# Routing gates: exponential with the negated maximum as bias, and the sum taken by the pick

### Which function is being tuned?

```python
# one gate, as L1_cond has it; the others differ in scale and number of experts
topw, topi = jax.lax.top_k(logits, TOP_K)
weights = jax.nn.softmax(topw, axis=-1)
gates = jnp.sum(jax.nn.one_hot(topi, E) * weights[..., None], axis=-2)
h = jnp.einsum('btd,erd->bter', x, A)
lora_out = jnp.einsum('bter,bte,eor->bto', h, gates, B)
...
x = x + _L0_ffn_ref(_L0_cond_ref(x, ...), ...)
x = x + _L1_ffn_ref(_L1_cond_ref(x, ...), ...)
```

### What does the change do?

The maximum is written negated and becomes the bias of the exponential, which reads the logits themselves. As the bias is one value for each partition, there is one ACTIVATE for each tile instead of one for the group. The pick is likewise one instruction for each tile, and writes the row's sum through its accumulator output. The subtraction and the separate sum are gone, and with the sum one step of the generator, so that one count of steps is 6 instead of 7.

```diff
@@ exps
-                act.wait_ge(shifted_ready, exps_done[0])
-                n = len(tiles)
-                nc.scalar.activation(expd[:, slot, 0:n, 0:e], shifted[:, slot, 0:n, 0:e],
-                                     ACT.Exp).then_inc(exp_ready, 1)
+                act.wait_ge(top_ready, exps_done[0])
+                for k in range(len(tiles)):
+                    last = nc.scalar.activation(expd[:, slot, k, 0:e], logits[:, slot, k, 0:e], ACT.Exp,
+                                                bias=neg_top[:, slot, k:k + 1])
+                last.then_inc(exp_ready, 1)
@@ gate
-                topped = count(nc.vector.tensor_reduce(top[:, slot, 0:n], lg, axis=AX_X, op=ALU.max))
+                nc.vector.tensor_reduce(neg_top[:, slot, 0:n], lg, axis=AX_X, op=ALU.max,
+                                        negate=True).then_inc(top_ready, 1)
                 at = count(nc.vector.tensor_tensor(ah, lg.unsqueeze(2).to_broadcast([P, n, e, e]),
                                                    lg.unsqueeze(3).to_broadcast([P, n, e, e]), ALU.subtract))
-                dve.wait_ge(dve_step, topped)
-                nc.vector.tensor_tensor(sh, lg, top[:, slot, 0:n].unsqueeze(2).to_broadcast([P, n, e]),
-                                        ALU.subtract).then_inc(shifted_ready, 1)
                 yield
...
-                at = count(nc.vector.scalar_tensor_tensor(out=pk, in0=rank[:, slot, 0:n, 0:e], scalar=TOP_K, in1=ex,
-                                                          op0=ALU.is_lt, op1=ALU.mult))
+                for k in range(n):
+                    at = count(nc.vector.scalar_tensor_tensor(
+                        out=pk[:, k, :], in0=rank[:, slot, k, 0:e], scalar=TOP_K, in1=expd[:, slot, k, 0:e],
+                        op0=ALU.is_lt, op1=ALU.mult, accum_out=total[:, slot, k:k + 1]))
                 yield
                 dve.wait_ge(dve_step, at)
-                at = count(nc.vector.reduce_sum(tot, pk, axis=AX_X))
-                yield
-                dve.wait_ge(dve_step, at)
-                at = count(nc.vector.reciprocal(inv[:, slot, 0:n], tot))
+                at = count(nc.vector.reciprocal(inv[:, slot, 0:n], total[:, slot, 0:n]))
@@ order on VectorE
-            run(mid2, 7)
+            run(mid2, 6)
             interleave(mid2, last2)
```

More of the change, by code:

```diff
@@ L139, in adaln_ffn_two_layers @@
         logits = sb("logits", [P, 2, HALF, E])
-        top = sb("top", [P, 2, HALF])
-        shifted = sb("shifted", [P, 2, HALF, E])
+        neg_top = sb("neg_top", [P, 2, HALF])
         expd = sb("expd", [P, 2, HALF, E])
@@ L185, in adaln_ffn_two_layers @@
         xT_ready = sem("xT_ready")
-        shifted_ready = sem("shifted_ready")
+        top_ready = sem("top_ready")
         exp_ready = sem("exp_ready")
@@ L509, in gate @@
                 bf = before[:, slot, 0:n, 0:e, 0:e]
-                sh = shifted[:, slot, 0:n, 0:e]
-                ex = expd[:, slot, 0:n, 0:e]
                 pk = picked[:, slot, 0:n, 0:e]
-                tot = total[:, slot, 0:n]
                 banks = [(k, cbank[tiles[k] // TPB][:, 0:TPB * w].rearrange("p (t n) -> p t n", n=w))
```

### What does the profiler show before the change?

The page is one execution under the profiler, slowest core; times in us unless marked ns, Lnnn a source line. Parts: engine busy times, 40 slices in busy tenths (PEclk is TensorE's granted clock), DMA queues, the critical chain, the costliest instruction groups (busy, mean ns, idle before and its releaser), DMA issues.

```text
span 70.0 us, 1169 instructions
## 1 busy us (share of the span) xinstructions
PE 64.8 (93%) x422; PEld 59.1 (84%) x422; DVE 46.6 (67%) x146; ACT 25.2 (36%) x55; POOL 16.8 (24%) x26
## 2 busy tenths in 40 slices
PE   1999999999999999999999999999999999999900
PEld 1999999997999998897879999788999989898400
DVE  3100499799569698681768854899688898876500
ACT  0700770696370629360093003103010330692620
POOL 5300004999967998000000000000000000000000
PEclk9999999999999999999999999999999999999999
DMA  0899999999980000000000000000000000059095
GB/s 0 249 384 295 378 312 273 373 424 353 279 156 4 0 0 0 0 9 0 5 0 0 0 0 0 0 0 0 0 9 0 0 0 0 0 218 379 28 380 193
DMA packets 7158, 8.23 MB, mean 118 GB/s; under 512 B 3994, under 2 KB 3998, under 8 KB 7026
## 3 DMA queue, kind: packets, MB, share of 16 engines
q1 hardware_dynamic: 6880, 7.65, 34.1%
q10 hardware_dynamic: 274, 0.52, 2.0%
HBM read 6.07 MB, written 2.10 MB: 117 GB/s over the span
## 4 chain that ended last, share of the span: by engine, by line
PE 93%; ACT 1%; POOL 1%; issue 1%; POOLq 0%
PE c L753 16%; PE t L667 11%; PE w L713 7%; PE w L677 7%; PE w L681 7%; PE w L685 7%; PE c L667 5%; PE w L844 5%; PE c L677 3%; PE c L727 3%; PE c L770 3%; PE c L685 3%; PE c L681 3%; PE w L781 3%; PE c L781 2%; PE c L791 2%
## 5 line engine op out<-in xcount | busy, mean ns | idle before, releaser
L753 PE MATMUL c<-Q,xT 128*128 128x204 f32 x64 | 11.8, 337 | 0.0
L753 PEld LDWEIGHTS c<-Q,xT 128*128 128x128 f32 x64 | 10.9, 190 | 0.1
L301 POOL TENSOR_TENSOR xT<-xTs_hi,xTs_lo 128x512 f32<-128x512 f32 x8 | 10.8, 1374 | 0.0
L713 PE MATMUL w<-ident 128*128 128x128 f32 x24 | 5.3, 407 | 1.5 <-POOL ident L280 1.5
L549 DVE SCALAR_TENSOR_TENSOR gated<-picked,inv,c 128x128 f32<-128x128 f32 (+1 forms) x24 | 6.4, 322 | 0.3
L713 PEld LDWEIGHTS w<-ident 128*128 128x128 f32 x24 | 4.9, 308 | 1.5 <-POOL ident L280 1.5
L330 ACT ACTIVATE expd<-shifted 128x32 f32<-128x32 f32 (+2 forms) x8 | 1.7, 219 | 11.0 <-DVE shifted L524 10.8
L562 DVE SCALAR_TENSOR_TENSOR xT<-c,bcol,xT 128x512 f32<-128x512 f32 x4 | 2.9, 748 | 2.3 <-PE c L685 2.3
L460 DVE TENSOR_TENSOR xTs_lo<-t,xTs_hi 128x512 fp32r<-128x512 f32 x5 | 3.3, 684 | 1.1 <-ACT xTs_hi L343 1.1
L667 PE MATMUL t<-ident,gated 128*128 128x128 f32 (+1 forms) x24 | 4.0, 275 | 0.0
L562 DVE SCALAR_TENSOR_TENSOR xT<-w,bcol,xT 128x512 f32<-128x512 f32 x4 | 3.0, 749 | 1.4 <-PE w L685 1.4
(11 more groups left out here) (151 smaller groups left out, 151.8 us busy)
## 6 DMA issues: line engine op xcount, KB each, us to landing
out_dram<-out_sb SPq DMA_DIRECT2D x8, 256.0 KB, 2.3
f0W_sb<-in_L_ffn_W_base_dram SPq DMA_DIRECT2D x1, 1024.0 KB, 8.6
x_sb<-in_x_dram SPq DMA_DIRECT2D x1, 1024.0 KB, 7.8
c1W_sb<-in_L_cond_W_dram SPq DMA_DIRECT2D x1, 1024.0 KB, 10.0
x_sb<-in_x_dram ACTq DMA_DIRECT2D x1, 512.0 KB, 4.5
x_sb<-in_x_dram SPq DMA_DIRECT2D x1, 512.0 KB, 5.3
c0B_sb<-in_L_cond_B_dram SPq DMA_DIRECT2D x1, 256.0 KB, 3.3
c0A_sb<-in_L_cond_A_dram SPq DMA_DIRECT2D x1, 256.0 KB, 9.3
```

Of the source, the lines that this page charges most:

```text
L301: nc.gpsimd.tensor_tensor(xT[:, :, s], xTs[0][:, :, s].bitcast(F32), xTs[1][:, :, s].bitcast(F32), ALU.add).then_inc(xT_ready, 1)
L713: nc.tensor.matmul(wide[1][:, 0:P], ident[:, :], ident[:, :], start=True, stop=True)
L753: nc.tensor.matmul(cbank[i // TPB][:, o:o + NQ], xT[:, c, i * P:(i + 1) * P], Q[:, c, :], start=(c == 0 and i % TPB == 0), stop=False, ski ...
```

### How long did it take before?

| what | value |
|---|---|
| time, 2 runs | 72.56 us median (71.54 to 73.57) |
| the profiled execution | 71.8 us, span 70.0 us |
| granted TensorE clock | 1.0 |
| PE busy | 64.8 us (93%), 422 instructions |
| VectorE (DVE) busy | 46.6 us (67%), 146 instructions |
| ScalarE (ACT) busy | 25.2 us (36%), 55 instructions |

### What was expected?

TensorE was taken to bound the kernel, filling 93% of the chain that ended last. The terms summed as 72.56 + 0.30 - 0.04, about 72.8 us, with a range of 71.6 to 74.0 us.

### Did it help?

Change in run time: +1.3%.

The changed kernel took 72.55 us (median of 11 runs, 72.07 to 73.69), and the kernel before 71.79 us in 10 runs (70.97 to 73.70). The ratio is 1.013, with a 95% interval of 1.0085 to 1.0175: slower by 1.3% of 71.8 us, about 0.9 us (0.6 to 1.3), while the medians differ by 72.55 - 71.79 = 0.76 us. The profiled execution took 72.31 us with a span of 70.3 us at a granted clock of 1.0. The span of before was 70.0 us, so the spans alone show only 0.3 us of it.

A forecast was written before the change was run, and what follows sets the result against it.

The forecast's parts named there:

- The sign: Whole kernel: slower, as the chain at the second gate of tiles 0 to 3 grows by 0.30 us, and TensorE with it.
- the term that carried it: Second gate of tiles 0 to 3: four picks add 0.51 us, the removed sum saves 0.21, growth 0.30 us.
- all gates but the second one of tiles 0 to 3: These gates, the kernel's end treated separately, were said to end before TensorE comes to them, so no time was added.
- The four picks in a gate without GpSimd: Second gate of tiles 0 to 3: three further picks at an estimated 0.17 us each, 0.51 us in all.
- The prediction's other case: Pick's sum runs free, picks 0.05 us apart: chain shortens by 0.06, time stays 72.5 us or falls a little below.
- The four exponentials: Second gate of tiles 0 to 3: they start earlier, at the maximum, and end about when the ranks are ready.
- No gain from the subtraction: Second gate of tiles 0 to 3: removing the shifted logits saves no time, as the shift ran inside the compare's wait.
- At the end of the kernel: A gate of two tiles loses 0.21 us and gains 0.17; at most 0.04 us comes back.

### Why the time fell in the range while its cause was not the one forecast

The prediction was 72.8 us within 71.6 to 74.0, with a growth of 0.30 - 0.04 = 0.26 us, and 0.84 on a change within 2%. Measured were 72.55 us and a ratio of 1.013, about 0.9 us more than the kernel before. The time lies in the range partly by luck: the 72.56 us that the sum began with came from two runs, and ten runs gave 71.79, so a base that was too high made up for a growth that was too small. The sign was right, but by luck too: the term that carried it, 0.30 us for the picks, measured 0.03. The growth was more than three times the forecast, and most of it comes from another place.

- **The main cause was ruled out in one sentence.** The prediction said that all gates but the second one of tiles 0 to 3 end before TensorE comes to them. The first gate did so before, by 28.26 - 27.41 = 0.85 us, but its one pick already took 0.86 us where the same shape takes 0.19 without GpSimd beside it: it was held by GpSimd's additions for x tiles 4 to 7, 1.3 us each. As four picks it was held twice in the profile (1.01 and 1.25 us), the group took 2.4 us, and TensorE's order lost 0.63 us. With these additions held back until this gate is over, the changed kernel came to 1.0024 (0.9972 to 1.0075) of the kernel before; with a single pick in this gate alone, to 1.0023 (0.9974 to 1.0072). The four picks put into this gate of the old kernel in place of pick and sum, and nothing else, made it slower by 1.15% (0.6 to 1.7%). The kernel before gained nothing from holding the additions back (1.0031, 0.9991 to 1.0070), though its pick fell from 0.86 to 0.19 us: its slack had hidden the wait.
- **The four picks in a gate without GpSimd** were put at 0.17 us each beyond the first, 0.51 against the 0.21 of the sum. They follow one another in 0.09 us, and pick to reciprocal took 0.45 us against 0.42. This term was sized too high: 0.03 us instead of 0.30. The prediction's other case, a sum that runs free beside its product with 0.05 us from pick to pick, was nearer. The spacing was taken from the four gated products, 0.19 us apart, which are wider (16 columns against 4) and read PSUM; which of the two makes their spacing, no run shows.
- **The four exponentials** should have ended about when the ranks are ready, and got no term. They took 0.86 us against 0.22 for the single one and ended at 52.13, when the rank step had ended at 51.87, and VectorE waited 0.28 us. So the chain did grow at the second gate of tiles 0 to 3, and TensorE lost 0.21 us there, but 0.18 of it by ScalarE and only 0.03 by the picks. With one exponential put back and the picks left as they are, the wait was gone; the time of that kernel can't be told from the one without this edit.
- **No gain from the subtraction** was right: it had run inside the wait for the compare, and the two steps around it stayed 0.25 us apart.
- **At the end of the kernel** up to 0.04 us was to come back. A chain of two tiles shortened from 0.40 to 0.29 us between pick and reciprocal, one wait of TensorE's loads, 0.19 us, vanished and the next grew from 0.22 to 0.32; nothing came back, as TensorE was 0.37 us late before these tiles and 0.37 at the end.

The main cause, outright: splitting the pick of the first gate exposes it several times to GpSimd's additions, and TensorE, which then waits for VectorE, loses there 0.63 of the 0.82 us that the profile shows. The runs show that the additions and the split are both needed. How often the picks are held in an execution is not counted: the profile of the changed kernel shows two of the four held, that of the old kernel with four picks one. That what they share is VectorE's second way into SBUF is the account of the Trainium skill, "SBUF — State Buffer", section "Who interferes with whom"; no run here tells it from another shared resource.

### What carries over to other kernels?

Before an instruction is split to save another, look at how long each instance of its group takes: here a maximum of 0.86 us beside a median of 0.18 said that something held it, and each part of the split can be held again. Slack read at a gate holds for the chain as it is, so it has to be checked against the stretched one, for every gate that shares its time with GpSimd. A bias for each tile turns one short ScalarE instruction into n longer ones, which fits only where the VectorE steps beside them are longer than these n: here four took 0.86 us, and VectorE had to wait 0.28 us for them.

### What did the runs show of the hardware?

- A short VectorE step with two SBUF inputs that meets a GpSimd addition ends when the addition does: picks ended at 25.06 and 26.33 in the changed kernel, additions at 25.03 and 26.31. Between two additions one short pick passed, then the next was held. In the old kernel with four picks, the subtraction ended at 25.43, an addition at 25.37.
- An accumulator output shows as an instruction of its own, `DVE_READ_ACCUMULATOR`, of 0.08 us. It lies under the next pick, so picks with sums still start 0.09 us apart.
- One exponential without a bias tile took 0.21 us for 8 columns and 0.22 for 16, and one with it 0.29 us for 4 or 8, four of them 0.86 to 0.88. The Trainium skill, "ScalarE: Activation LUTs", section "What ACT_TABLE_LOAD costs", gives each pointer operand about 93 ns more and lets neighbours overlap by as much. The rows agree: the operand costs 0.29 - 0.21 = 0.08 us, and the second exponential starts 0.20 us behind the first. An estimate for four by the page's overlap is 3 x (0.29 - 0.09) + 0.29 = 0.89 us.
